# Attention in a fused two-layer kernel: GpSimd adds three of four key blocks, TensorE's sums take two operands, GpSimd makes the norm's low parts

**Profile.** One profiled execution on the slowest core, in us unless ns is written; L12 is line 12 of the kernel. 1 busy time (PEld: TensorE's weight loads), 2 busy tenths in 40 slices (PEclk: granted clock), 3 DMA queues, 4 the chain that ended last, 5 costly groups with the idle time before them and its releaser, 6 DMA issues.

```text
span 2784.1 us, 38594 instructions
## 1 busy us (share of the span) xinstructions
PE 2721.3 (98%) x14394; PEld 2140.9 (77%) x14394; DVE 1616.3 (58%) x2369; ACT 1161.8 (42%) x1858; POOL 944.8 (34%) x787
## 2 busy tenths in 40 slices
PE   8999999999998999999999999999999999999998
PEld 6677677677666888888888888888877777777775
DVE  6876876876774343434344444444766666666666
ACT  4544554554553343434444343434433333333331
POOL 3867867867864020202111121303020220220200
PEclk9999999999998999999999999999999999999999
DMA  5433423423444110101010100031100010010001
GB/s 178 100 85 92 106 79 94 106 77 100 100 129 140 43 53 0 53 0 53 0 53 0 53 15 38 21 130 60 51 33 16 31 46 16 31 46 16 31 31 46
DMA packets 53348, 163.55 MB, mean 59 GB/s; under 512 B 9184, under 2 KB 9696, under 8 KB 43616
## 3 DMA queue, kind: packets, MB, share of 16 engines
q1 hardware_dynamic: 52192, 161.26, 18.9%
q10 hardware_dynamic: 1024, 0.53, 0.1%
HBM read 85.73 MB, written 25.17 MB: 40 GB/s over the span
## 4 chain that ended last, share of the span: by engine, by line
PE 91%; DVE 6%; ACT 1%; DMA 1%; issue 1%; ACTq 0%; SPq 0%; POOL 0%; DVEq 0%; POOLq 0%
PE bank L844 50%; PE bank L870 13%; PE bank L399 4%; PE bank L1009 4%; PE bank L530 3%; PE bank L625 3%; PE bank L414 3%; PE bank L484 3%; PE bank L574 3%; DVE negmax L491 2%; DVE h L359 2%; DVE Of L597 1%; PE bank L584 1%; PE bank L298 1%; PE bank L248 1%; PE bank L1338 1%
## 5 line engine op out<-in xcount | busy, mean ns | idle before, releaser
L844 PE MATMUL bank<-h,up 128*128 128x512 f32 x6144 | 1431.5, 391 | 0.3 <-issue 0.3
L844 PEld LDWEIGHTS bank<-h,up 128*128 128x128 f32 x6144 | 1149.9, 188 | 240.8 <-issue 1.0
L543 ACT ACTIVATE PT<-bank 128x512 f32<-128x512 f32 x512 | 297.1, 599 | 275.1 <-PE bank L530 258.8
L870 PE MATMUL bank<-hidden,dn 128*128 128x512 f32 x1536 | 367.6, 389 | 0.0
L900 DVE TENSOR_TENSOR prod<-bank,act 128x512 f32<-128x512 f32 x128 | 88.5, 692 | 473.1 <-PE bank L844 473.1
L491 DVE TENSOR_REDUCE negmax<-bank 128x1 f32<-128x512 f32 x512 | 336.2, 679 | 40.9 <-PE bank L484 40.2
L861 ACT ACTIVATE act<-bank 128x512 f32<-128x512 f32 x256 | 153.2, 598 | 493.8 <-PE bank L844 345.2
L870 PEld LDWEIGHTS bank<-hidden,dn 128*128 128x128 f32 x1536 | 288.3, 188 | 59.8
L322 POOL TENSOR_TENSOR nrm<-nrm 128x4 f32<-128x4 f32 x69 | 20.0, 291 | 882.3 <-DVE nrm L312 878.7
L1074 ACT ACTIVATE act<-hid 128x512 f32<-128x512 f32 x128 | 80.9, 632 | 362.2 <-DVE hid L1096 362.2
L530 PEld LDWEIGHTS bank<-QK 98*128 98x128 f32 x1024 | 181.8, 191 | 64.2 <-issue 17.9
(11 more groups left out here) (120 smaller groups left out, 3031.3 us busy)
## 6 DMA issues: line engine op xcount, KB each, us to landing
QK<-stage SPq DMA_DIRECT2D x384, 128.0 KB, 2.3
xr<-x SPq DMA_DIRECT2D x24, 1024.0 KB, 4.8
xn<-x SPq DMA_DIRECT2D x23, 1024.0 KB, 4.8
x<-xr SPq DMA_DIRECT2D x16, 1024.0 KB, 3.9
rawB<-wB SPq DMA_DIRECT2D x16, 768.0 KB, 5.9
rawC<-wC SPq DMA_DIRECT2D x16, 512.0 KB, 3.7
out<-xr SPq DMA_DIRECT2D x7, 1024.0 KB, 3.9
rawD<-wD SPq DMA_DIRECT2D x8, 512.0 KB, 5.7
```

Of the source, the lines that this page charges most:

```text
L543: act_.activation(PT[k % 2][:, 2 * half:2 * half + 2, hh], bank[E_BANK[r % 2]][:, :].rearrange("p (t q) -> p t q", t=2), ACT.Exp).then_inc ...
L844: mm = pe.matmul(bank[to][:, :], up[:, p, a, D * half + 128 * kt:D * half + 128 * kt + 128], h[:, par, c, kt], start=(k == 0), stop=(k == 11))
L870: mm = pe.matmul(bank[Y_BANK[m]][:, :], dn[:, p, a, 128 * m:128 * m + 128], hidden[:, p, c], start=(first and k == 0), stop=(last and k == 2))
```

**Timings so far.**

| what | value |
|---|---|
| time, median of 3 runs | 2784.41 us (2780.64 to 2785.28) |
| time of the profiled execution | 2785.89 us |
| its span | 2784.1 us |
| busy TensorE (matmul) | 2721.3 us, 98% |
| busy VectorE | 1616.3 us, 58% |
| busy ScalarE | 1161.8 us, 42% |
| busy GpSimd | 944.8 us, 34% |
| GpSimd, one addition of `add_keys`, mean | 2434, 2393 and 2427 ns (lines 553, 558, 560) |
| GpSimd, one low part of the norm (line 359, other layers), mean | 1337 ns |

**Reference program.**

```python
def _ada_rmsnorm(x, t, gamma_w, beta_w):
    gamma = (t @ gamma_w.T)[:, None, :]
    beta = (t @ beta_w.T)[:, None, :]
    return gamma * _rmsnorm(x) + beta

def _attention(x, W_q, W_k, W_v, W_o):
    q = split(x @ W_q.T)
    k = split(x @ W_k.T)
    v = split(x @ W_v.T)
    attn = jax.nn.softmax(scale * jnp.einsum('bnqd,bnkd->bnqk', q, k), axis=-1)
    o = jnp.einsum('bnqk,bnkd->bnqd', attn, v)
    o = o.transpose(0, 2, 1, 3).reshape(b, l, dm)
    return o @ W_o.T

x = x + a_alpha * _attention(_ada_rmsnorm(x, t, attn_gamma_w, attn_beta_w), W_q, W_k, W_v, W_o)
```

**Change tried.** GpSimd adds three key blocks (two additions in place of three); TensorE's key sums take `acc` and the fourth block of `PT`, accumulated in PSUM. The norm's low parts go from VectorE to GpSimd, three after octet 2's additions and one after octet 3's. The low row of the score maxima is placed by SyncE's queue ahead of even octets, the staging of K moves one step earlier on ScalarE, and in the last tile the four output projections have a bank each, so that nine of the twelve matmuls of all four are put ahead of the wait for the last group.

```diff
-LO_AT = ((3, 3), (3, 5), (3, 7), (4, 2))
+HI_EARLY = 3
+ADDS = (2,) * OCT
...
-        def rows_place(act_, b, n):
+        def row_place(eng, b, n, a):
             o, (i, u) = OCT * b + n, place_of(n)
-            for a, made in ((0, s_mh), (1, s_ml)):
-                act_.wait_ge(made, o + 1)
-                act_.dma_start(QK[96 + a:97 + a, i, 0, :, 256 * u:256 * u + 256].bitcast(F),
-                               mrow[:, a].bitcast(F)).then_inc(s_mr, 16)
+            eng.wait_ge((s_mh, s_ml)[a], o + 1)
+            eng.dma_start(QK[96 + a:97 + a, i, 0, :, 256 * u:256 * u + 256].bitcast(F),
+                          mrow[:, a].bitcast(F)).then_inc(s_mr, 16)
...
-                at_least(act_, s_acc, 3 * (o - 1))
+                at_least(act_, s_sum, o - 1)
...
+        def adds_before(b, k):
+
+            return sum(ADDS) * b + sum(ADDS[:k])
+
         def add_keys(pool, b, k):
...
-            pool.wait_ge(s_acc, 3 * o + 1)
-            pool.tensor_tensor(to, to, src[2], ALU.add).then_inc(s_acc, 1)
-            pool.wait_ge(s_acc, 3 * o + 2)
-            pool.tensor_tensor(to, to, src[3], ALU.add).then_inc(s_acc, 1)
+            for i in range(1, ADDS[k]):
+                pool.wait_ge(s_acc, n + i)
+                pool.tensor_tensor(to, to, src[i + 1], ALU.add).then_inc(s_acc, 1)
...
-            pe.wait_ge(s_acc, 3 * o + 3)
+            if ADDS[k]:
+                pe.wait_ge(s_acc, adds_before(b, k + 1))
+            if ADDS[k] < 3:
+                pe.wait_ge(s_exp, 8 * o + 8)
             to = take_shared(pe, b, ("sum", k, 0))
-            for hh in range(4):
-                mm = pe.matmul(to[32 * hh:32 * hh + 32, 0:256],
-                               ones[:, 0:DH], acc[:, hh], start=True, stop=True)
+            parts = ([acc] if ADDS[k] else [PT[k % 2][:, 0]]) + [PT[k % 2][:, kt] for kt in range(ADDS[k] + 1, 4)]
+            for i, part in enumerate(parts):
+                for hh in range(4):
+                    mm = pe.matmul(to[32 * hh:32 * hh + 32, 0:256], ones[:, 0:DH], part[:, hh],
+                                   start=(i == 0), stop=(i == len(parts) - 1))
...
+        def out_bank(b, m):
+
+            return bank[E_BANK[m - 2] if b == B - 1 and m >= 2 else PJ_BANK[m % 2]]
+
         def attn_out(pe, jobs, b, m, first=0, last=12):
...
-                attn_out(pe, jobs, b, 0, 9, 12)
-                attn_out(pe, jobs, b, 1, 9, 12)
-                attn_out(pe, jobs, b, 2)
-                attn_out(pe, jobs, b, 3)
+                attn_out(pe, jobs, b, 2, 0, 9)
+                attn_out(pe, jobs, b, 3, 0, 9)
+                for m in range(KT):
+                    attn_out(pe, jobs, b, m, 9, 12)
...
-                    if r == 6 and k % 2 == 1 and (k < 4 or not last):
+                    if r == 5 and k % 2 == 1 and (k < 4 or not last):
                         stage_k(k // 2, 1)
...
-                        rows_place(act_, b, k + 1)
+                        row_place(act_, b, k + 1, 0)
+                        if k % 2 == 0:
+                            row_place(act_, b, k + 1, 1)
...
-                    if (k, r) in LO_AT:
-                        norm_lo(dve, b + 1, 0, LO_AT.index((k, r)))
...
             for k in range(OCT):
-                add_keys(pool, b, k)
+                if ADDS[k]:
+                    add_keys(pool, b, k)
                 if k in (2, 4, 6):
                     group_lo(pool, b, (k - 2) // 2)
                 if k < 3:
                     norm_mul(pool, b + 1, k + 1)
+                if k == 2:
+                    for kt in range(HI_EARLY):
+                        norm_lo(pool, b + 1, 0, kt)
+                if k == 3:
+                    for kt in range(HI_EARLY, KT):
+                        norm_lo(pool, b + 1, 0, kt)
...
             for k in range(OCT):
+                if k % 2 == 1 and (k + 1 < OCT or not last):
+                    row_place(sp, b, k + 1, 1)
```

More of the change, by code:

```diff
@@ L544, in probs @@
                             bank[E_BANK[r % 2]][:, :].rearrange("p (t q) -> p t q", t=2), ACT.Exp).then_inc(s_exp, 1)
+        def adds_before(b, k):
+            return sum(ADDS) * b + sum(ADDS[:k])
         def add_keys(pool, b, k):
-            o = OCT * b + k
+            o, n = OCT * b + k, adds_before(b, k)
             src = [PT[k % 2][:, kt].rearrange("p h q -> p (h q)") for kt in range(4)]
@@ L613, in group_lo @@
             eng.tensor_tensor(O[:, 1, g], Of[:, :], O[:, 0, g], ALU.subtract).then_inc(s_ol, 1)
+        def out_bank(b, m):
+            return bank[E_BANK[m - 2] if b == B - 1 and m >= 2 else PJ_BANK[m % 2]]
         def attn_out(pe, jobs, b, m, first=0, last=12):
             i, _ = job(jobs, b, f"O{m}")
-            to = bank[PJ_BANK[i]]
-            if first == 0:
+            to = out_bank(b, m)
+            if first == 0 and (b < B - 1 or m < 2):
                 bank_free(pe, jobs, b, f"O{m}")
@@ L755, in residual @@
                 dve.wait_ge(s_xr, 16 * (b + 1))
-            src, free = job_done(dve, JOBS_LAST if b == B - 1 else JOBS_TILE, b, f"O{m}")
+            _, free = job_done(dve, JOBS_LAST if b == B - 1 else JOBS_TILE, b, f"O{m}")
+            src = out_bank(b, m)
             dve.scalar_tensor_tensor(out=xr[:, m], in0=src[:, :], scalar=mod(b, A_A, m), in1=xr[:, m],
@@ L1401, in _ @@
             rows_hi(act_, -1, OCT)
-            rows_place(act_, -1, OCT)
+            for a in range(2):
+                row_place(act_, -1, OCT, a)
             for hh in range(4):
```

**Forecast.** TensorE was taken to set the time in attention: +27.7 us for second operands, -32 for VectorE's relief, +4 for GpSimd's late low part, -5 at the last tile's end, about -5 us, 2779 us; range 2768 to 2793 us.

**Outcome.**

| | before | after |
|---|---|---|
| time, median of 12 runs each | 2784.39 us (2779.11 to 2785.86) | 2777.43 us (2774.52 to 2778.70) |
| span of the profiled execution | 2784.1 us | 2774.5 us |
| busy TensorE | 2721.3 us | 2733.3 us |
| busy GpSimd | 944.8 us | 822.0 us |

The account below looks back on a forecast made before the run.

Parts of the forecast that it names:

- the end of the last tile: Last tile: 18 output matmuls, 4.1 us, move into the 5.3 us wait for VectorE's last low part; earlier sums give another microsecond.
- the relief less the loss: Attention tiles: 4 us per tile recovered from VectorE waits, less about half a microsecond for GpSimd's late fourth low part.
- The price of the second operand: TensorE's key sums: a further block costs 0.43 us per octet, 27.7 us over sixty-four octets, all on the path.
- VectorE's freedom from the low parts: Attention tiles: without the low parts and smaller waits nearby, 4 us per tile recovered, 32 us over eight tiles.
- GpSimd's late fourth part: Octet 3: the fourth low part, behind two additions, comes about half a microsecond late for projection Q2, about 4 us in all.
- The strongest way to a slower time: Only listed waits vanish (20 us), GpSimd's low parts stall TensorE one operation per tile (11 us): +14 us, 2798 us; slower: 0.20.
- the listed waits: TensorE's waits listed in the profile before: 17.9 us over seven tiles, 20 us over eight.

**Why the forecast of 2779 us was near, and where its sum was wrong.**

The measured 2777.4 us lie 1.6 us below the forecast, inside its range of 2768 to 2793 us. But of the forecast's -5 us nearly all was to come at the end of the last tile, with the seven tiles before it even; the trace shows the seven tiles 5.9 us longer and the last one 12.3 us shorter. Two terms were mis-sized in opposite directions: the relief less the loss in each of the seven tiles, 2.6 us where the forecast had 3.5, and the last tile, 12.3 us where it had about 5. That the number came out so near is luck in part.

**The main cause of the gain is the last tile, and in it the wait ahead of the output projections.** With the four output banks alone, and nothing else of the change, the kernel took 2777.9 us: the whole measured gain. In this wait 18 matmuls now run, and the stretch from the last key sums to the next layer fell by 6.1 us. The other edits together are worth nothing in the total: beside the banks alone, the whole change made the seven tiles 6.1 us longer, as TensorE's second operand costs more there than the other edits win, and the last tile 5.4 us shorter.

**The price of the second operand was right.** The forecast took 0.43 us for each of 64 octets, all on TensorE's path and with the saved addition hidden, from the time that the values take per key block. In the changed kernel the sums take 1.00 us where they took 0.57. With the third addition given back to GpSimd in six of eight octets the kernel took 2760.8 us, and its seven tiles lost 0.41 us for each second operand taken away. This one term, 26 us by 64 x 0.41, is what eats the rest of the change. Octets 2 and 3 kept the second operand in that run, so that their third additions would be free too is not shown.

**The relief in the tiles was given to the wrong edit, and the loss was too small.** The forecast put 4 us per tile on VectorE's freedom from the low parts, and half a microsecond of loss on GpSimd's late fourth part, which with the second operands is about even. Measured, a tile got 0.84 us longer, so the relief less the loss was 3.46 - 0.84 = 2.6 us. The octet in which VectorE had made the low parts gave 1.5 us of it: it went from 12.65 to 11.59 us with a second operand more. (The forecast's 12.72 us took the start from the timeline and the end from the chain; by the timeline alone it is 12.65, an excess of 3.3 us over its neighbours and not 3.4.) The two octets ahead of it, each with a shorter wait for VectorE before, gave the other 1.1 us.

The runs split it by edit as follows. With the low parts back on VectorE each of the seven tiles lasted only 1.0 us longer. With the fourth low part made ahead of GpSimd's second addition each lasted 1.0 us less, so the late part cost twice what was forecast; behind it, by the chain of waits, ScalarE keeps another 0.9 us of excess in that octet, which the forecast did not see. Without the late part the relief is thus 3.6 us, near the 4 us of the forecast, but only 2 us of it come from VectorE's low parts. The row of the maxima placed from SyncE's queue and the earlier staging, which the forecast left out of its sum, gave 0.73 us per tile when they were made alone. The last 0.9 us, by difference, come with the two additions on GpSimd in place of three, the one edit of the tiles that was not made alone. They lie in the octet of the low parts, and VectorE's low parts there took 1359 in place of 1491 ns, 0.5 us per tile; the rest stays open.

**The end of the last tile was sized too small, for the clock.** The forecast moved 4.1 us of matmuls into a wait of 5.3 us. The stretch from the last key sums to the next layer fell by 6.1 us. Behind the long wait, TensorE ran its 30 output matmuls in 0.304 us each, the first 2.7 us of them at a granted clock of 0.50, 1.2 GHz, the last 4 us at 1.00, 2.4 GHz; with the wait filled the clock stayed at 1.00, and 12 matmuls took 2.97 us, 0.248 us each. By these durations the clock is worth 1.7 us of the 6.1 us, an estimate. The Trainium skill says in "TensorE: Matmul & The Clock Gate", section "What's actually happening", that "activity releases the throttle"; the trace agrees.

**The rest of the last tile was not seen as a place of its own.** The forecast counted it as one more tile, about even; up to its last key sums it went from 91.25 to 85.00 us, 6.25 us shorter. It has no next tile to project, so no Q2 waits for GpSimd's low part: low parts back on VectorE made it 3.7 us longer, and rows and staging alone made it 5.1 us shorter than before. The granted clock is part of this: it fell and rose with the waits, with a mean of 0.89 up to the last key sums before and 0.94 after. The parts, 3.7 and 5.1 us and the 6.9 us of the four banks, less 3.2 us for the second operands of eight octets, make 12.5 us, where 12.3 were measured; with single executions that differ by about 1 us in this tile, so close a sum is luck in part.

**The strongest way to a slower time did not come.** It needed that only the listed waits vanish and that GpSimd stalls Q2 by 1.34 us in every tile. The stall was 1.0 us, near that; but more than the listed waits went, 3.6 us per tile and not 2.5, and the end gave more.

**What to carry to other kernels.**

Price each part of a bundled change against the engine that sets the time: here work was moved to the bound engine (0.41 us, 64 times) to relieve one whose work was hidden in at least six of eight octets, and the kernel with six eighths of that taken back was 17 us faster. When work moves from one helper engine to another, look for its first reader and for what stands ahead of it in the new engine's queue; one operation put ahead of another was worth 6.4 us here. Filling a wait on TensorE can be worth more than the matmuls moved into it, where the matmuls behind it had run at the lower clock: 18 matmuls of 4.4 us moved here, and 6.1 us were won. And before an operation is called slow on its engine, look at what another engine does beside it: the same low part took 0.67 us on VectorE or up to 2.5 us, as the next section shows.

**What was not expected of the hardware.**

VectorE's low part of the norm, 128 x 512 elements with two inputs from SBUF, took 1491 ns on average in the seven tiles before; a subtraction of the same shape, the low part of the last group of heads, took 693 ns on VectorE in the same tiles. On GpSimd the norm's low part takes 1275 ns after. The groups of the kernel before, seven tiles (busy us, mean ns of one):

```profile
L359 DVE TENSOR_TENSOR h<-xn,h 128x512 fp32r<-128x512 f32 x28 | 41.7, 1491 | 0.0
...
L613 DVE TENSOR_TENSOR O<-Of,O 128x512 fp32r<-128x512 f32 x7 | 4.8, 693 | 30.1 <-ACT O L608 30.1
```

The difference is what GpSimd does at the time. The kernel with the low parts back on VectorE, in which GpSimd makes one addition fewer per octet, shows it. VectorE's four low parts in its middle tile (start us, us):

```profile
506.06 1.60 DVE L360 TENSOR_TENSOR h<-xn,h 128x512 fp32r<-128x512 f32 x1
509.11 0.67 DVE L360 TENSOR_TENSOR h<-xn,h 128x512 fp32r<-128x512 f32 x1
513.13 2.49 DVE L360 TENSOR_TENSOR h<-xn,h 128x512 fp32r<-128x512 f32 x1
517.34 0.68 DVE L360 TENSOR_TENSOR h<-xn,h 128x512 fp32r<-128x512 f32 x1
```

GpSimd's operations beside them:

```profile
505.82 1.29 POOL L621 TENSOR_TENSOR O<-Of,O 128x512 fp32r<-128x512 f32 x1 [1.34 <-ACT O L616]
507.07 1.72 POOL L342 TENSOR_TENSOR xn<-xn,ss 128x512 f32<-128x512 f32 x1
509.99 2.38 POOL L557 TENSOR_TENSOR acc<-PT 128x1024 f32<-128x1024 f32 x1 [1.21 <-PE bank L592]
512.69 2.38 POOL L563 TENSOR_TENSOR acc<-acc,PT 128x1024 f32<-128x1024 f32 x1 [0.32 <-ACT PT L543]
521.96 2.38 POOL L557 TENSOR_TENSOR acc<-PT 128x1024 f32<-128x1024 f32 x1 [6.89 <-ACT PT L543]
```

The second and the fourth low part meet no GpSimd operation and take 0.67 and 0.68 us; in the kernel before, with GpSimd at work beside them, the same two took 1.47 and 1.07 us. The first and the third start while GpSimd works, and each ends 0.55 us after the operation that it met. So it is in all of the attention's tiles: in this kernel and the one before, 50 low parts (of the norm and of the heads) that started beside a GpSimd operation ended 0.54 to 0.56 us after it, and the 30 others took 0.67 to 0.69 us. Most of a long low part is thus waiting. The low part that TensorE awaits at the end of the last tile is one of them: before, it took 1.73 us beside GpSimd's sums of squares for the next norm, and 0.69 us in the other tiles.

This fits what the Trainium skill says in "GPSIMD Engine Reference", section "8. Key points", that the two engines share SBUF interfaces and contend when VectorE reads two inputs from SBUF.
